# Hand-over from the state space stage to attention: who issues the last stores, when the weights are split, and how the first score operands are filled

**Profile.** One profiled execution on the slowest core, in us unless ns is written; L12 is line 12 of the kernel. 1 busy time (PEld: TensorE's weight loads), 2 busy tenths in 40 slices (PEclk: granted clock), 3 DMA queues, 4 the chain that ended last, 5 costly groups with the idle time before them and its releaser, 6 DMA issues.

```text
span 1508.3 us, 24312 instructions
## 1 busy us (share of the span) xinstructions
PE 1303.1 (86%) x8529; PEld 1049.6 (70%) x8576; DVE 1044.4 (69%) x2740; ACT 696.2 (46%) x2024; POOL 446.4 (30%) x472
## 2 busy tenths in 40 slices
PE   0776699999999999999996699999998598998884
PEld 0665477777777777777774577777776487787773
DVE  8984578887878787888874678999999233333331
ACT  1993265665555656565653533333332123333332
POOL 2993211111101111111011014555557422233222
PEclk9998699999999999999997799999999799999998
DMA  4364455444445544433336123622221246677773
GB/s 151 73 124 91 100 148 144 131 135 137 136 144 162 163 126 113 126 113 107 103 85 186 51 77 136 245 94 92 89 87 60 66 144 222 213 245 230 240 231 83
DMA packets 104473, 203.63 MB, mean 135 GB/s; under 512 B 23697, under 2 KB 40593, under 8 KB 103456
## 3 DMA queue, kind: packets, MB, share of 16 engines
q1 hardware_dynamic: 78384, 165.68, 36.4%
q0 software_dynamic: 24688, 35.35, 8.9%
q10 hardware_dynamic: 1280, 1.05, 0.3%
HBM read 105.02 MB, written 81.07 MB: 123 GB/s over the span
## 4 chain that ended last, share of the span: by engine, by line
PE 51%; DVE 16%; DMA 12%; ACT 11%; issue 5%; POOL 3%; SPq 2%; ACTq 0%; POOLq 0%; DVEq 0%
PE pj L747 15%; DMA out_h<-y,xg 7%; PE pj L758 6%; PE pg L1023 4%; PE py L1124 4%; PE pu L1023 4%; PE pta L815 3%; ACT turned L151 2%; ACT scaled L150 2%; PE s L799 2%; DVE p L652 2%; DMA xg<-slot_rows 2%; DVE tl L592 2%; POOL out_h L1438 2%; PE ptb L815 2%
## 5 line engine op out<-in xcount | busy, mean ns | idle before, releaser
L747 PE MATMUL pj<-wh_qkv,xh 128*128 128x512 f32 x384 | 162.8, 424 | 16.6 <-DVE tl L592 9.0
L480 POOL DMA_DIRECT2D stack<-tl x128 | 63.9, 505 | 361.4 <-DVE tl L592 358.0
L747 PE MATMUL pj<-wh_qkv,xl 128*128 128x512 f32 x384 | 153.6, 400 | 0.0
L747 PE MATMUL pj<-wl_qkv,xh 128*128 128x512 f32 x384 | 153.3, 399 | 0.0
L1438 POOL DMA_INDIRECT out_h<-y,xg x64 | 89.8, 1404 | 212.7 <-ACT y L1521 107.8
L1547 DVE COPY xTe<-px 128x320 f32<-128x320 f32 x64 | 28.4, 486 | 176.8 <-PE px L1459 176.8
L991 POOL DMA_INDIRECT slot_rows<-xn,slots x128 | 126.7, 990 | 49.2 <-issue 37.8
L652 DVE TENSOR_SCALAR p<-p,rden 128x128 f32<-128x128 f32 (+1 forms) x512 | 135.8, 318 | 6.8
L514 ACT ACTIVATE p<-s,nbias 128x128 f32<-128x128 f32 x256 | 90.5, 369 | 101.9 <-DVE nbias L642 101.9
L331 PE MATMUL psk<-q,cw 64*64 64x128 f32 x1024 | 65.8, 279 | 61.1 <-DVE q L284 59.1
L331 PEld LDWEIGHTS psk<-q,cw 64*64 64x64 f32 x1024 | 58.8, 136 | 67.9 <-POOLq L316 46.2
(11 more groups left out here) (222 smaller groups left out, 3572.7 us busy)
## 6 DMA issues: line engine op xcount, KB each, us to landing
stack<-th SPq DMA_DIRECT2D x252, 128.0 KB, 3.9
stack<-tl POOLq DMA_DIRECT2D x128, 128.0 KB, 3.8
wg<-in_gate SPq DMA_DIRECT2D x32, 512.0 KB, 4.3
wu<-in_up SPq DMA_DIRECT2D x32, 512.0 KB, 6.0
wd<-in_down SPq DMA_DIRECT2D x32, 512.0 KB, 7.0
slot_rows<-bare SPq DMA_DIRECT2D x8, 1320.0 KB, 6.8
xg<-slot_rows SPq DMA_DIRECT2D x32, 330.0 KB, 3.6
hres<-h_dram SPq DMA_DIRECT2D x16, 512.0 KB, 5.0
```

The source lines that it names most:

```text
L480: g.dma_start(stack[t.other][part * DH:(part + 1) * DH, k, h].bitcast(F32), tl[h * DH:(h + 1) * DH, k].bitcast(F32)).then_inc(low_stacked, 16)
L747: last = mm(dst, a, b, start=(m == 0), stop=(m == len(parts) - 1))
```

**Old kernel.**

- time, median of 3 runs: 1513.45 us (1511.98 to 1513.57)
- profiled execution: its own time: 1510.08 us
- profiled execution: span: 1508.3 us
- TensorE busy: 1303.1 us (86%)
- VectorE busy: 1044.4 us (69%)
- ScalarE busy: 696.2 us (46%)
- GpSimd busy: 446.4 us (30%)
- chain that ended last: PE 51%, DVE 16%, DMA 12%, ACT 11%, issue 5%, POOL 3%

**Computes.**

```python
def reference(x, tok_*, attn_*, ffn_*):              # x: (16, 256, 64, 2)
    # state space: A, B, dt give one decaying complex exponential per state
    dtA = A * dt[:, None]
    Ct = B[None] * C / (1.0 - dtA / 2) * dt[:, None]  # C is x, as complex numbers
    dA_log = jnp.log((1.0 + dtA / 2) / (1.0 - dtA / 2))
    h = 2.0 * jnp.einsum('chn,hnl->chl', Ct, jnp.exp(dA_log[:, :, None] * l)).real  # (16, 256, 512)
    # attention, 16 heads of 32, causal, rotary
    n = _layernorm(h)
    q, k, v = n @ wq.T, n @ wk.T, n @ wv.T
    q, k = _apply_rope(q), _apply_rope(k)
    probs = softmax(where(causal, einsum('bqhd,bkhd->bhqk', q, k) * scale, -inf))
    h = h + einsum('bhqk,bkhd->bqhd', probs, v) @ wo.T
    # mixture of 32 experts, 4 per token, and a shared expert
    return h + _moe_forward(_layernorm(h), ...)
```

**Change tried.**

- The last chunk's second half of stores is issued by GpSimd, with a semaphore of its own, and no longer by ScalarE.
- GpSimd's rounding of the weights and the first `deviate` stand ahead of those stores (they were the first instructions of its attention program).
- The low parts of the query, key and value weights (`lower_w` 0, 1, 2) are made after slots 1, 2 and 3 of the last chunk; before, 0 and 1 came after slot 3 and 2 after the rotation of `q0`.
- In the first turn the transposed q and k come in the order qTa, kTa, qTb, kTb. The stacks are filled by pairs of head groups, 64 KB a DMA, 24 DMAs a pair: of each pair SyncE issues 8, ScalarE 4 and GpSimd 12. The scores of head group 0 wait for pair 0, those of head group 2 for pair 1.

```diff
--- before.py
+++ after.py
@@ -93,19 +93,21 @@
     c_loaded = [sem(f"c_loaded{u}") for u in range(3)]
     q_low, slot_scaled, q_ready, w_ready = sem("q_low"), sem("slot_scaled"), sem("q_ready"), sem("cw_ready")
     k_ready, kout_ready = sem("k_ready"), sem("kout_ready")
-    h_written = [sem(f"h_written{u}") for u in range(2)]
+    h_written, last_written = [sem(f"h_written{u}") for u in range(2)], sem("last_written")
     js = lambda i: slice(i * JG, (i + 1) * JG)
 
     def wait_rows(eng, chunks):
 
-        for u in range(2):
-            eng.wait_ge(h_written[u], chunks // 2 * 128)
-
-    def store(eng, i, h2):
+        eng.wait_ge(h_written[0], chunks // 2 * 128)
+        eng.wait_ge(h_written[1], chunks // 2 * 128 - (64 if chunks == NCHUNK else 0))
+        if chunks == NCHUNK:
+            eng.wait_ge(last_written, 64)
+
+    def store(eng, i, h2, written):
         for a in range(NHI):
             p0 = h2 * 64 + a * NB
             dst = h_dram.rearrange("(c j e) d -> e c j d", c=NB, e=2)[h2, :, js(i), a * LO:(a + 1) * LO]
-            eng.dma_start(dst, kout[p0:p0 + NB, i % 2, :, :]).then_inc(h_written[i % 2], 16)
+            eng.dma_start(dst, kout[p0:p0 + NB, i % 2, :, :]).then_inc(written, 16)
 
     def sp_program(sp):
         sp.dma_start(prm[:, :, :], params[:, :, :]).then_inc(prm_in, 16)
@@ -124,7 +126,7 @@
                 attn.sp_first_rows(sp, 0)
             sp.wait_ge(kout_ready, (i + 1) * NSLOT)
             for h2 in range(2 if i < NCHUNK - 1 else 1):
-                store(sp, i, h2)
+                store(sp, i, h2, h_written[i % 2])
             if i + 3 < NCHUNK:
                 load(i + 3)
         wait_rows(sp, NCHUNK)
@@ -164,8 +166,6 @@
                 evict(n - 2)
         evict(NSTEP - 2)
         evict(NSTEP - 1)
-        act.wait_ge(kout_ready, NSTEP)
-        store(act, NCHUNK - 1, 1)
         attn.act_first(act)
 
     def dve_program(dve):
@@ -314,6 +314,9 @@
             ch.did(g.tensor_tensor(wi[:, 1, :, 1:NHI], wa[:, 1], wb[:, 0], ALU.add))
             ch.wait(pool)
             pool.sem_inc(w_ready, 1)
+        attn.pool_first(pool)
+        pool.wait_ge(kout_ready, NSTEP)
+        store(pool, NCHUNK - 1, 1, last_written)
 
     def pe_program(pe):
         for n in range(NSTEP):
@@ -354,10 +357,12 @@
     od_full, oh_ready, ol_ready = sem("od_full"), sem("oh_ready"), sem("ol_ready")
     hres_loaded = sem("hres_loaded")
     x_loaded, low_stacked = sem("x1_loaded"), sem("low_stacked")
+    first_stacked, first_low = [sem(f"first_stacked{u}") for u in range(2)], [sem(f"first_low{u}") for u in range(2)]
+    first_lower = sem("first_lower")
     first_rows = [sem(f"first_rows{u}") for u in range(2)]
 
     HEADS = (range(GH), range(0, 2), range(2, GH))
-    FIRST_USES = ["xT0", "q0", "k0", "v0", "xT1", "q1", "k1", "qTa", "qTb", "kTa", "kTb", "v1"]
+    FIRST_USES = ["xT0", "q0", "k0", "v0", "xT1", "q1", "k1", "qTa", "kTa", "qTb", "kTb", "v1"]
     USES = ["xT0", "xT1", "O0", "O1", "q0", "q1", "k0", "qTa", "qTb", "k1", "kTa", "kTb", "v0", "v1"]
     FIRST_ROTATED = ["q0", "k0", "q1", "k1"]
     ROTATED = ["q0", "q1", "k0", "k1"]
@@ -404,11 +409,17 @@
     def sp_first_rows(sp, u):
         sp.dma_start(x[:, u], batch(h_dram, 0)[:, u]).then_inc(first_rows[u], 16)
 
-    def fill(sp, t, k, parts=None):
+    def first_fill(eng, src, pair, k, part, done):
+        gs = slice(2 * pair, 2 * pair + 2)
+        for h in range(GH):
+            eng.dma_start(stack[0][part * DH:(part + 1) * DH, k, h, gs].bitcast(F32),
+                          src[h * DH:(h + 1) * DH, k, gs].bitcast(F32)).then_inc(done, 16)
+
+    def fill(sp, t, k):
         if k == 0:
-            sp.wait_ge(s_full, max(t.b, 0) * (NG * 3))
+            sp.wait_ge(s_full, t.b * (NG * 3))
         sp.wait_ge(th_ready, (t.b + 1) * 4 + 2 * k + 2)
-        for part in parts or ((0, 2) if k else (0, 1)):
+        for part in (0, 2) if k else (0, 1):
             for h in range(GH):
                 sp.dma_start(stack[t.other][part * DH:(part + 1) * DH, k, h].bitcast(F32),
                              th[h * DH:(h + 1) * DH, k].bitcast(F32)).then_inc(stacked, 16)
@@ -422,6 +433,12 @@
         def body(t):
             if t.outputs:
                 store(t.b - 1, t.pj("O0")[1] + 1)
+            if t.first:
+                for pair in range(2):
+                    sp.wait_ge(th_ready, 2 * pair + 1)
+                    for part in range(2):
+                        first_fill(sp, th, pair, 0, part, first_stacked[pair])
+                return
             if t.projects:
                 fill(sp, t, 0)
             if t.attends:
@@ -431,7 +448,7 @@
                 projected(sp, t, "q1")
                 ffn.sp_weights(sp, 0)
             if t.projects:
-                fill(sp, t, 1, (2,) if t.first else None)
+                fill(sp, t, 1)
             if t.b in range(8):
                 ffn.sp_clear(sp, t.b)
             if t.b == NB - 2:
@@ -451,16 +468,26 @@
         store(NB - 1, LAST + 1)
         sp.wait_ge(h2_stored, NB * 16)
 
-    def pool_program(pool):
+    def deviate(pool, b, u=slice(0, 2), count=None):
+        pool.wait_ge(mv_ready, b + 2 if count is None else count)
+        nc.gpsimd.tensor_tensor(rstd[:, u], vare[:, u], half[:, u], ALU.pow).then_inc(rstd_ready, 1)
+
+    def pool_first(pool):
         g = nc.gpsimd
-
-        def deviate(b, u=slice(0, 2), count=None):
-            pool.wait_ge(mv_ready, b + 2 if count is None else count)
-            g.tensor_tensor(rstd[:, u], vare[:, u], half[:, u], ALU.pow).then_inc(rstd_ready, 1)
 
         def round_weights(k):
             pool.wait_ge(w_loaded[k], 16)
             g.tensor_copy(high(k).rearrange("p c d -> p (c d)"), staged(k)).then_inc(wh_ready, 1)
+
+        g.memset(half[:], -0.5).then_inc(half_set, 1)
+        round_weights(0)
+        pool.wait_ge(half_set, 1)
+        deviate(pool, 0, slice(0, 1), 1)
+        for k in range(1, 4):
+            round_weights(k)
+
+    def pool_program(pool):
+        g = nc.gpsimd
 
         def body(t):
             if not t.projects:
@@ -470,8 +497,17 @@
                 pool.wait_ge(pj_full[n], before + 1)
                 g.dma_start(x[:], batch(h_dram, t.b + 2)).then_inc(x_loaded, 16)
                 if not t.first:
-                    deviate(t.b + 2)
-            pool.wait_ge(s_full, max(t.b, 0) * (NG * 3))
+                    deviate(pool, t.b + 2)
+            if t.first:
+                for pair in range(2):
+                    for k, part in enumerate((2, 1)):
+                        pool.wait_ge(first_lower, 2 * pair + k + 1)
+                        first_fill(pool, tl, pair, k, part, first_low[pair])
+                    first_fill(pool, th, pair, 1, 2, first_low[pair])
+                deviate(pool, 1)
+                ffn.pool_bare(pool)
+                return
+            pool.wait_ge(s_full, t.b * (NG * 3))
             for k, part in enumerate((2, 1)):
                 for name in ("kTa", "kTb") if k else ("qTa", "qTb"):
                     n, before = t.pj(name)
@@ -479,17 +515,7 @@
                 for h in range(GH):
                     g.dma_start(stack[t.other][part * DH:(part + 1) * DH, k, h].bitcast(F32),
                                 tl[h * DH:(h + 1) * DH, k].bitcast(F32)).then_inc(low_stacked, 16)
-            if t.first:
-                deviate(1)
-                ffn.pool_bare(pool)
-
-        g.memset(half[:], -0.5).then_inc(half_set, 1)
-        round_weights(0)
-        pool.wait_ge(half_set, 1)
-        deviate(0, slice(0, 1), 1)
-        for k in range(1, 4):
-            round_weights(k)
-        deviate(0, slice(1, 2), 2)
+        deviate(pool, 0, slice(1, 2), 2)
         body(FIRST)
         for t in turns:
             body(t)
@@ -548,10 +574,11 @@
         t = FIRST
         copy(act, t, "v0", vv[:, t.other, 0], None)
         copy(act, t, "xT1", xh[:, 1], xh_ready)
-        for k in range(2):
-            for part in range(2):
+        for part in range(2):
+            for k in range(2):
                 copy(act, t, "qk"[k] + "T" + "ab"[part], th[:, k, 2 * part:2 * part + 2], th_ready)
-        fill(act, t, 1, (0,))
+            act.wait_ge(th_ready, 2 * part + 2)
+            first_fill(act, th, part, 1, 0, first_stacked[part])
         copy(act, t, "v1", vv[:, t.other, 1], None)
         for t in turns:
             body(t)
@@ -601,9 +628,10 @@
             statistics(dve, 0, [0])
         elif step == 3:
             normalise(dve, 0, [0])
-            lower_w(dve, 0)
             lower_x(dve, FIRST, 0)
-            lower_w(dve, 1)
+            lower_w(dve, 2)
+        else:
+            lower_w(dve, step - 1)
 
     def dve_program(dve):
         v = nc.vector
@@ -659,7 +687,7 @@
         def lower_qk(t, name):
             k, b = "qk".index(name[0]), "ab".index(name[2])
             lower(dve, t, name, tl[:, k, 2 * b:2 * b + 2], th[:, k, 2 * b:2 * b + 2], th_ready,
-                  (t.b + 1) * 4 + 2 * k + b + 1)
```

(23 more changed lines are left out.)

**Predicted.** It took a chain of single steps at about 119 to 177 us, TensorE idle between them, as the bound. Hand-over 2.9 and projections 1.3 make 4.2 us; with the fill about 8.3 us, giving 1505.0 us, range 1501.0 to 1509.5.

**Effect.** About level: a run takes 0.47% less time than it did.

| | before | after |
|---|---|---|
| median time | 1513.51 us (6 runs, 1511.34 to 1517.74) | 1505.80 us (6 runs, 1502.94 to 1507.50) |
| ratio, 95% interval | | 0.9953 (0.9936 to 0.9969) |
| span of the profiled execution | 1508.3 us | 1505.4 us |
| rotation of k1 starts (VectorE) | 156.05 us | 153.01 us |
| first scores start (TensorE) | 177.35 us | 171.25 us |

The ratio is worth 7.1 us (4.7 to 9.7). The two profiled executions differ by only 2.9 us in their spans, so the end of one pair of profiles can't be read for this. The start of the first scores serves better: it lies right behind the part that was changed.

What follows compares the result with a forecast made beforehand.

Steps and rivals of the forecast that it cites:

- Stores off ScalarE: Hand-over of batch 0's first rows: copy 3.4 us sooner with stores on GpSimd, less 0.5 us for weight splits, net 2.9 us.
- The clock: TensorE after the idle stretch of 4.8 us: with a shorter one the clock may stay up, up to 2.6 us, half a chance.
- the third split out of the way: First projections: with that split gone from between the rotations, k0's rotation waits only for its matmuls, an estimated 1.3 us more.
- the sum: Gain at the second transposition of batch 0: 2.9 us from the hand-over and 1.3 us from the first projections, 4.2 us.
- The fill: Ahead of the first scores: GpSimd's 24 issues take 12.1 us and become the limit; batch 1's transposition about 168, scores about 169.
- The danger that the prediction named: Issues stretch on full queues, delaying the qTb copy and batch 1's rows; scores later, end about 1517 us; slower 0.04.
- Everything behind it should only move: Behind the stretch of about 119 to 177 us: TensorE's steady work only shifts, so time saved should come off the end.

**Why the prediction came out right in its time, and which steps of it missed.**

**The cause.** The kernel is faster because TensorE starts the first scores of attention sooner: 171.25 us instead of 177.35, 6.1 us of the 7.1 us (4.7 to 9.7) measured. 3.1 us of it come from filling the score operands in two pairs of head groups: the stretch from the last projection to the scores is 18.2 us in all three kernels that fill so and differ only ahead of it (18.24, 18.23, 18.15), and 21.2 or 21.3 us in both that fill whole. The fill alone made the kernel 4.4 us faster (2.0 to 6.8). The other 3.0 us of this pair of profiles were gained ahead of that stretch, by the hand-over: GpSimd in place of ScalarE issues the last stores, and the weights are split earlier. It brought the second transposition of batch 0 to 142.72 us from 146.61. Up to the last projection's end the clock takes part of this back, and there two profiles of the same code differ by up to 2.4 us, so its 3.0 us are less sure. Its useful part is the stores: on top of the fill, their move without the splits' move brought that transposition from 145.99 to 140.70 us and the kernel from 1505.12 to 1497.88 us.

The prediction of 1505.0 us, range 1501.0 to 1509.5, held: 1505.80 us. It had the first scores 8.3 us sooner, 2.2 us more than they came. That the total is within 0.8 us is partly luck, as the steps show.

**Stores off ScalarE: right in kind, its net mis-sized.** The step said that the first rows' copy comes 3.4 us sooner, less 0.5 us for weight splits that slightly overfill VectorE's gaps, so 2.9 us net. The net was 0.64 us. The failing term is the 0.5 us: it took a split's duration from a place where GpSimd was idle (2.29 us). In the gaps GpSimd rounds the same weights, the splits took 3.91 and 3.31 us, and the last matmuls of the stage started 2.78 us later. With the splits put back in their old places the copy came at 127.52 us instead of 130.34. The Trainium skill, page "GPSIMD Engine Reference", section "1. Specifications", says that GpSimd and VectorE share their SBUF interfaces and get in each other's way when VectorE's instruction has two SBUF inputs. The trace agrees: the split has two, and both sides were slowed (the rounding from 1.88 to 3.95 us). The other two kernels with the splits in the gaps repeat it: 3.95 and 3.31 us, 3.98 and 3.31 us.

**The clock: right, and it paid for that miss.** The prediction gave half a chance to a clock that stays up after a shorter pause, worth up to 2.6 us. TensorE's pause ahead of q0 shrank from 4.84 to 1.41 us, the clock stayed at 1.00 through all three projections, and q0's 12 matmuls ran in 2.8 us, where the first 14 of before took 6.1 us at 0.50. The other three kernels with the stores on GpSimd paused 1.41 us too and ran q0 at the high clock; the one that left them on ScalarE paused 4.86 us and ran q0 at the low one. Together with the third split out of the way, k0's rotation started 4.6 us sooner (137.54 against 142.15).

**A wait that the sum left out.** The sum had only VectorE ahead of the second row block. The stores that GpSimd issued from 130.67 us landed at 137.5 us, and the block's load could be issued only then: 137.59 against 133.98 us before. VectorE waited 0.62 us for it. So of 4.6 us at the rotation 3.9 us were left at the second transposition; the sum had 4.2 us there. That is near by luck: the copy brought 0.64 us and not 2.9, and the clock, which the 4.2 left out, filled the gap.

**The clock once more, the other way.** Ahead of the second transposition TensorE then paused 2.46 us, before 1.27 us, and q1 and k1 took 8.13 us against 7.38. That cost 0.8 us that no term had. All three profiles with the stores on GpSimd and the splits in the gaps show it: pauses of 2.3 to 2.7 us, and 8.1 to 8.5 us for q1 and k1; the three others paused 1.3 us and took 5.8 to 7.4 us.

**The fill: the limit was named rightly.** The prediction said that GpSimd's 24 issues become the limit and take 12.1 us, and that batch 1's rows wait behind them. They took 11.74 us, and with the deviation moved between the pairs the stretch to the scores shrank by another 3.6 us. The forecast of 168 us for the transposition of batch 1's rows was 1.4 us early, because the issues began at 156.05 us and not at 154.6; k1's rotation was only 3.0 us sooner, and not 4.2. The scores came 2.2 us later than forecast. The rest is once more the clock: behind a pause of 4.47 us that transposition's 8 matmuls took 1.94 us at 0.50, where they had taken 1.08 us before. The danger that the prediction named, stretched issues, did show and cost nothing: ScalarE's first four issues took 2.53 us and held its copy of qTb back to 159.10 us, but GpSimd came to the DMAs that need it only at 161.92.

**"Everything behind it should only move": not so in single executions.** Late in attention the gain was still whole: the last head group of the second-to-last batch was copied at 795.57 against 801.93 us, 6.4 us sooner. Right behind it the load of the shared weights took 11.6 us from issue to use before (792.64 to 804.23) and 8.4 us after (786.42 to 794.81), which added some 3 us more, so that the first expert matmul came 10.0 us sooner (1194.8 against 1204.8); and the experts' stage, the same code, took 303.5 us before and 310.6 us after, with TensorE waiting 6.4 and 15.2 us for expert weights. In the profiles of the other four kernels that load took 7.4 to 9.4 us and those waits 5.2 to 7.5 us, with the same code. This is why the profiles' spans differ by 2.9 us where the scores differ by 6.1.

**What stays open.** The 7.1 us measured and the 6.1 us at the scores agree within the interval. Not settled is how much of the hand-over's part reaches the end when the stores and the splits are moved and the stacks are filled whole: that trace has the scores 2.5 us sooner, and its time was 0.9999 of before (0.9982 to 1.0016). Nor was it tried which part of the new fill, the order of the transposes, the halves or GpSimd's larger share, gives its 3.1 us.

**What to carry to other kernels.**

Before work is put into the gaps of an engine, look at what the engine that shares its memory path does in those gaps, and take the duration from a row with the same neighbour busy: here 2.28 us became 3.9 and 3.3, and the gaps lay on the critical path. When a transfer is split so that the first half gates less, count the issues and not the bytes, and look at what else the issuing engine owes: here moving one small instruction between the halves took another 3.6 us out of the stretch. With effects of 3 us in 1500, compare stretches between landmarks right around the change, in more than one profile: the times of the unchanged kernel alone ranged over 15 us, a landmark behind the same code moved by up to 2.4 us, and the stretch from k1 to the scores repeated within 0.1 us.

**What the runs showed of the hardware.**

- **VectorE and GpSimd hold each other up.** A 128x2048 subtraction with two SBUF inputs took 2.28 us alone and 3.91 and 3.31 us beside GpSimd's rounding, and one rounding went from 1.88 to 3.95 us. A 128x512 normalisation beside it went from 0.54 to 1.44 us. Little was gained by the overlap: three roundings and two subtractions that take 10.2 us one by one (3 x 1.88 and 2 x 2.28) took from 119.06 to 128.74 us, 9.7 us. GpSimd's `pow` of 128x2 beside such a subtraction went from 0.73 to 1.96 us in one profile and 2.69 us in another, and there the subtraction kept its 2.29 us.
- **GpSimd's issue time didn't follow the size.** One issue took 0.49 us for 128 KB in the kernel before and 0.50 us for 64 KB after; so halving the pieces doubles GpSimd's time for the same bytes.
- **The clock after a pause isn't the same in each execution.** The last 32 matmuls of the state space stage, behind the same splits, ran in 2.02 us at 1.00 in one profile and in 3.73 us at 0.50 in another, of a kernel whose code is the same up to there. The Trainium skill, page "TensorE: Matmul & The Clock Gate", section "Part 1: The HAM clock gate", says that the number of slow matmuls differs between runs of the same kernel; these two profiles agree.
- **The same tail scatters.** From the first expert matmul to the end it took 302.4 to 310.6 us in the six profiles, with the same code in all.
